# Two fp32 matmuls of zeros in front of each fetch of registers in the count stage

## The chip, the cores and the metric

The kernel runs on one core of a Trainium2 chip. The metric is the device time of one execution in microseconds (us). Each time below is from runs of the whole kernel; the profile is one further execution, taken with the hardware profiler on.

## The reference, cut to what matters

Four graph layers over 3125 nodes of 128 features and 103125 edges sorted by destination. The first two sum messages over edges, and the kernel does that through a matrix of counts (how often does source s feed destination d):

```python
h = relu(layernorm(x))
x = x + L0(h, src, dst)          # gated sum of messages: segment_sum(messages[src], dst), then a GRU cell
x = x + L1(relu(layernorm(x)))   # three rounds of segment_sum(h[src], dst) / counts
x = x + L2(...)                  # mean over neighbours, two linear layers
x = x + L3(...)                  # attention over the edges, then a feed-forward part
```

The change touches only the stage that builds the count matrix, `count_matrix`.

## The kernel before

The edges lie in tiles of 128, one edge in each partition. A *step* is one tile of edges against one window of 5 destinations. For each step TensorE multiplies a 128x128 fp16 one-hot matrix (the low seven bits of the source, `lows`) with a 128x125 fp16 one-hot matrix (the high bits of the source and the destination in its window, `keys`), and adds the product to a slot of 128 columns in PSUM (L762). Both one-hot matrices are made by VectorE (L725), sixteen steps to a chunk, in a ring of three chunks.

Eight windows (8 slots) fill one pair of PSUM banks, and there are four pairs. Eight steps are a *stride*; there are 1431 steps and 179 strides. Which slot a step adds to depends on the data, so the column of each product comes from a register. ScalarE copies one pair of banks to SBUF after each stride (`read_out`, L769): the pair that has the most recently finished windows, again chosen by registers.

TensorE does the following for stride j, in this order in its queue:

- if j is a multiple of `AHEAD` = 3, one fetch of 28 words into registers (`k.values`, L751; the load itself is recorded at L119, the line of the helper): three strides of eight columns, three addresses of the bank pair to clear ahead, one word of padding
- a wait until ScalarE has made the copies up to number j - 2
- two matmuls of zeros into one column each (`clear`, L740), which start a new group on the two banks of the pair that is cleared ahead
- for the first stride of a chunk, a wait for VectorE's chunk
- eight matmuls (L762), the last of which releases ScalarE's next copy and, every second stride, VectorE's next chunk

There are 60 fetches. Each L740 and each L762 matmul has a step of its own in TensorE's sequencer that works out its address from a register (FUSED_REGOPS in the trace). Ahead of the loop, sixteen matmuls with fixed addresses clear all eight banks: eight of 512 columns (L745) and eight of one column (L740, called at L746).

The stage behind begins with fp32 matmuls: transposes of the nodes (L891) and the message product (L885), and then uses the counts.

Of the kernel before, what the change touches and what calls it, by code (L numbers as in the profile page):

```python
# [5 lines left out]
F32 = mybir.dt.float32  # L6
# [9 lines left out]
P = 128  # L16
# [14 lines left out]
AHEAD = 3  # L31
# [637 lines left out]
def load_nodes(k, e, to, loaded):  # L669

    s, full = k.s, (k.s.nb - 1) * P
    e.dma_start(to[:, 0:s.nb - 1, :], k.io["x"][0:full, :].rearrange("(b l) f -> l b f", l=P)).then_inc(*loaded.up(16))
    e.dma_start(to[0:s.last, s.nb - 1, :], k.io["x"][full:s.n, :]).then_inc(*loaded.up(16))
# [5 lines left out]
def count_matrix(k, c, counts, room, nodes, w_nodes, factors):  # L679

    s, w = k.s, k.s.w
    keep, ring, cols = c.KEEP, 3, s.nb * s.w
    wide = STRIDE * w
    per = keep // STRIDE
    chunks = -(-s.csteps // keep)
    with ExitStack() as scope:  # L690
        def sb(name, shape, dt=F32):
            return k.sb(scope, name, shape, dt)
        lows = room.bitcast(F16)[:, 0:ring * keep * P].rearrange("p (r n v i) -> p r n v i", r=ring, n=keep // 2, i=2)
        keys = sb("keys", [P, ring, keep // 2, cols, 2], F16)
        none = sb("none", [P, 512], F16)
        consts, hots, cleared, counted, copied = (k.flag(x) for x in (
            "count_constants", "hots", "cleared", "counted", "copied"))
        loaded, padded, w_loaded = k.flag("nodes_loaded"), k.flag("nodes_padded"), k.flag("message_weights_loaded")
        v, norm = k.flag("count_vector"), Norm(k, scope, nodes, room=factors)

        stats_at, moments_at, root_at, factors_at, rows_at = 4, 29, 64, 38, 90
        assert moments_at == stats_at + s.nb and factors_at < chunks and rows_at + 2 * s.nb < s.strides
        flat = k.psum[:, :, :].rearrange("p b n -> p (b n)")

        with k.nc.Block() as block:
            @block.sync
            def _(e):
                e.wait_ge(padded.sem, padded.at(1))
                load_nodes(k, e, nodes, loaded)
                w_nodes.load(e, w_loaded)  # L710
                e.wait_ge(w_loaded.sem, w_loaded.at(16 * 5))

            @block.vector
            def _(e):
                e.memset(none[:, :], 0.0).then_inc(*consts.up())
                e.memset(nodes[:, s.nb - 1, :], 0.0).then_inc(*padded.up())
                for q in range(chunks):
                    lo, few = q * keep, min(keep, s.csteps + s.csteps % 2 - q * keep)
                    if q >= ring:
                        e.wait_ge(counted.sem, counted.at(min(s.strides, (q - ring + 1) * per)))  # L720
                    for to, table, of in ((lows, c.lows, c.low), (keys, c.keys, c.key)):
                        wide_of = to.shape[3]
                        of_step = of[:, lo:lo + few].rearrange("p (n o i) -> p n o i", o=1, i=2)
                        every = table[:, :, :].rearrange("p (o v) i -> p o v i", o=1)
                        e.tensor_tensor(  # L725
                            to[:, q % ring, 0:few // 2, :, :], every.to_broadcast([P, few // 2, wide_of, 2]),
                            of_step.to_broadcast([P, few // 2, wide_of, 2]), ALU.is_equal).then_inc(*hots.up())
                    if q == stats_at:
                        e.wait_ge(loaded.sem, loaded.at(32))
                    if stats_at <= q < moments_at:  # L730
                        norm.stats_of(e, q - stats_at)
                    if q == moments_at:
                        norm.moments_of(e)
                    if q == factors_at:
                        norm.factors_of(e, v)

            @block.tensor
            def _(e):
                def clear(bank):
                    return e.matmul(bank, none[:, 0:P], none[:, 0:1], start=True, stop=True, skip_group_check=True)  # L740
                words = c.place[0:1, :, :].rearrange("p a b -> p (a b)")
                last_slot = (STRIDE * PAIRS - 1) * SLOT
                e.wait_ge(consts.sem, consts.at(1))
                for i in range(BANKS):
                    e.matmul(k.bank[i], none[:, 0:P], none[:, :], start=True, stop=True, skip_group_check=True)  # L745
                    last = clear(k.bank[i][:, 511:512])  # L746
                last.then_inc(*cleared.up())
                for j in range(s.strides):
                    if j % AHEAD == 0:
                        at = j // AHEAD * c.words  # L750
                        fetched = k.values(ENGINE.PE, words, at, at + c.words, last_slot)  # L751
                    place = fetched[j % AHEAD * STRIDE:(j % AHEAD + 1) * STRIDE]
                    ahead = fetched[AHEAD * STRIDE + j % AHEAD].with_bounds(min_val=0, max_val=(PAIRS - 1) * 1024)
                    if j >= 2:
                        e.wait_ge(copied.sem, copied.at(j - 1))
                    for i in range(2):
                        clear(flat[:, 512 * i + 511:][:, bass.ds(ahead, 1)])
                    if j % per == 0:
                        e.wait_ge(hots.sem, hots.at(2 * (j // per) + 2))
                    for i in range(j * STRIDE, min(s.csteps, (j + 1) * STRIDE)):  # L760
                        hot = (slice(None), i // keep % ring, i % keep // 2, slice(None), i % 2)
                        last = e.matmul(flat[:, bass.ds(place[i - j * STRIDE], cols)], lows[hot], keys[hot], start=False, stop=True,  # L762
                                        skip_group_check=True)
                    last.then_inc(*counted.up())

            @block.scalar
            def _(e):
                def read_out(pair, column, few=STRIDE):
                    return e.activation(  # L769
                        counts[:, :, column].rearrange("p h (a j) -> p h a j", j=w),  # L770
                        pair.rearrange("p b (a n) -> p (b a) n", n=SLOT)[:, 0:few, 0:cols].rearrange(
                            "p a (h j) -> p h a j", j=w), ACT.Copy)
                outs = Registers(k, ENGINE.Activation, c.out[0:1, :], s.strides, (PAIRS << 16) - 1, 8)
                for j in range(s.strides):
                    if j % 8 == 0:
                        out = outs.take(j)
                    pair = (out[j % 8] >> 16).with_bounds(min_val=0, max_val=PAIRS - 1)
                    column = (out[j % 8] & 0xffff).with_bounds(min_val=0, max_val=wide * (s.fills - 2))
                    if j:
                        e.wait_ge(counted.sem, counted.at(j))  # L780
                        e.wait_ge(copied.sem, copied.at(j))
                    else:
                        e.wait_ge(cleared.sem, cleared.at(1))
                    read_out(k.psum[:, bass.ds(2 * pair, 2), :], bass.ds(column, wide)).then_inc(*copied.up())
                    if j == root_at:
                        norm.scalar(e)
                    if rows_at <= j < rows_at + 2 * s.nb and (j - rows_at) % 2 == 0:
                        norm.row(e, nodes[:, (j - rows_at) // 2, :], (j - rows_at) // 2, ACT.Relu)
                e.wait_ge(counted.sem, counted.at(s.strides))
                for fill in range(s.fills - 2, s.fills):  # L790
                    e.wait_ge(copied.sem, copied.at(copied.n))
                    pair = 2 * (fill % PAIRS)
                    few = min(STRIDE, s.windows - fill * STRIDE)
                    read_out(k.psum[:, pair:pair + 2, :],
                                       slice(fill * wide, fill * wide + few * w), few).then_inc(*copied.up())
        k.stage_over()
# [1818 lines left out]
```

## Time and profile before

| | before |
|---|---|
| median of three runs | 2266.26 us (2262.9 to 2266.92) |
| the profiled execution | 2262.0 us, span 2260.2 us |
| count stage in the span | 75.9 to 418.3 us |
| TensorE's mean granted clock | 0.829 of 2.4 GHz |

The span goes from the first to the last instruction in the trace; the execution's own time is 1.8 us longer. PE is TensorE's matmul row, PEld its row of weight loads, ACT ScalarE, DVE VectorE. PEclk is the clock that TensorE was granted: 1.0 is 2.4 GHz and 0.5 is 1.2 GHz. Instructions of the sequencers alone (waits, address steps, register loads) don't count as busy time. The times that a timeline gives are counted from the start of the span.

### The profile page before, as it was taken

The numbers are of one execution on the slowest core, as the hardware profiler recorded it, in microseconds if no ns is written. First come the engines' busy times: TensorE is split into PE (matmuls) and PEld (weight loads), VectorE is DVE, ScalarE is ACT, GpSimd is POOL, SyncE is SP. The second block draws the span as 40 slices with busy tenths as digits, with TensorE's granted clock in tenths as the row PEclk, the third lists the DMA queues.
The fourth block names the chain that finished last, engine by engine and source line by source line (L and its number), as shares of the span: only waits on it lengthen the run. The fifth ranks groups of instructions, "written<-read, shape, count | busy, mean of one in ns | idle before, by whom it ended". The sixth has DMA issues, their size and how long they took to land. (4 is left out here: it accounts for less than half of the span.)

```text
span 2260.2 us, 34196 instructions
## 1 busy us (share of the span) xinstructions
PE 1654.8 (73%) x10041; PEld 1349.7 (60%) x10041; DVE 1508.6 (67%) x3160; ACT 971.5 (43%) x2277; POOL 910.7 (40%) x880
## 2 busy tenths in 40 slices
PE   4566666799799998955676766667767777677756
PEld 2455555555478886734466656656666666666644
DVE  4766666477653242477677777867767767787875
ACT  0355565677355233430234335335335335344535
POOL 1000000000000000027777777777777777777800
PEclk9555555799899999977788899898898897998877
DMA  2100000000124000033343433334333333343211
GB/s 70 60 1 1 1 1 1 8 0 0 29 83 129 26 1 9 1 101 91 87 98 88 96 95 96 89 95 97 88 94 93 94 94 92 94 95 92 61 38 29
DMA packets 134435, 136.88 MB, mean 61 GB/s; under 512 B 28689, under 2 KB 105074, under 8 KB 134258
## 3 DMA queue, kind: packets, MB, share of 16 engines
q0 software_dynamic: 27776, 60.71, 12.4%
q1 hardware_dynamic: 106482, 73.98, 11.6%
q8 instruction: 91, 1.49, 0.3%
q14 instruction: 86, 0.70, 0.1%
HBM read 129.67 MB, written 4.92 MB: 60 GB/s over the span
## 5 line engine op out<-in xcount | busy, mean ns | idle before, releaser
L2024 POOL DMA_INDIRECT rows<-x_l,src x856 | 891.2, 1041 | 290.4 <-issue 260.7
L2092 PE MATMUL psum<-both,node_hot 128*128 128x144 f32 x1712 | 300.5, 330 | 206.9 <-DVE both L2286 181.3
L2092 PEld LDWEIGHTS psum<-both,node_hot 128*128 128x128 f32 x1712 | 261.3, 219 | 233.4 <-issue 202.8
L2039 PE MATMUL psum<-w_e,edges 128*128 128x272 f32 x856 | 322.9, 464 | 53.9 <-DVE z L2199 43.7
L2041 PEld LDWEIGHTS psum<-x_r,hot 128*128 128x128 f32 x1712 | 311.0, 222 | 50.4
L2041 PE MATMUL psum<-x_r,hot 128*128 x1712 | 309.8, 310 | 0.0
L2199 DVE TENSOR_TENSOR z<-psum,rows 128x544 f32<-128x544 f32 x214 | 154.3, 721 | 229.6 <-issue 145.5
L2149 ACT ACTIVATE apart<-iota,minus_rel 128x128 f32<-128x128 f32 x828 | 261.9, 386 | 0.0
L769 ACT ACTIVATE counts<-psum (+1 forms) x181 | 181.5, 1003 | 176.2 <-PE psum L762 112.2
L1118 POOL TENSOR_TENSOR ht<-ht,mix_rows 128x512 f32<-128x512 f32 (+1 forms) x7 | 7.8, 1149 | 596.7 <-ACT mix_rows L1159 596.7
L762 PE MATMUL psum<-keys,x 128*128 128x125 f16 x1431 | 204.0, 284 | 0.0
L1233 PE MATMUL psum<-halves,counts 128*128 128x257 f16 (+1 forms) x1725 | 194.7, 274 | 4.2 <-DVE halves L1386 3.9
L2039 PEld LDWEIGHTS psum<-w_e,edges 128*128 128x128 f32 x856 | 160.1, 227 | 60.1 <-issue 31.9
L725 DVE TENSOR_TENSOR x<-low_table,c_low 128x2048 f16<-128x2048 f16 x90 | 109.6, 1218 | 116.3 <-PE psum L762 114.8
L1233 PEld LDWEIGHTS psum<-halves,counts 128*128 128x128 f16 (+1 forms) x1725 | 169.6, 99 | 29.3 <-DVE halves L1386 4.5
L762 PEld LDWEIGHTS psum<-keys,x 128*128 128x128 f16 x1431 | 148.6, 104 | 25.8 <-issue 2.0
L2304 DVE TENSOR_TENSOR acc<-acc,psum 128x144 f32 x428 | 128.5, 300 | 44.6 <-PE psum L2092 7.5
L2212 DVE TENSOR_REDUCE alpha<-z 128x32 f32<-128x544 f32 x214 | 152.5, 713 | 1.4 <-issue 0.3
L2145 ACT ACTIVATE both<-weight 128x64 f32<-128x64 f32 x214 | 52.9, 247 | 232.1 <-PE psum L2092 229.8
L2205 DVE SCALAR_TENSOR_TENSOR z<-z,att 128x512 f32<-128x512 f32 x214 | 146.6, 685 | 1.1
L2286 DVE TENSOR_TENSOR both<-rows,weight 128x512 f32<-128x512 f32 x214 | 143.9, 680 | 0.2 <-ACT weight L2136 0.2
L740 PE MATMUL psum<-none 128*128 128x1 f16 x366 | 58.8, 184 | 105.6 <-ACT counts L769 97.7
(328 smaller groups left out, 2187.3 us busy)
## 6 DMA issues: line engine op xcount, KB each, us to landing
rel_row<-e_rel_rows SPq DMA_DIRECT2D x107, 256.0 KB
edges<-edge_t SPq DMA_DIRECT2D x428, 32.0 KB
rows<-x_l,src POOLq DMA_INDIRECT x856
edge_part<-edge_t SPq DMA_DIRECT2D x40, 320.0 KB, 3.2
x_r<-x_l SPq DMA_DIRECT2D x1, 1632.0 KB
ht<-x SPq DMA_DIRECT2D x6, 256.0 KB, 2.9
new<-e_new_before SPq DMA_DIRECT2D x12, 128.0 KB
new<-e_new_behind SPq DMA_DIRECT2D x12, 128.0 KB
```

The source lines that it names most:

```text
L762: last = e.matmul(flat[:, bass.ds(place[i - j * STRIDE], cols)], lows[hot], keys[hot], start=False, stop=True, skip_group_check=True)
L769: return e.activation(counts[:, :, column].rearrange("p h (a j) -> p h a j", j=w), pair.rearrange("p b (a n) -> p (b a) n", n=SLOT)[:, 0:f ...
L1233: last = e.matmul(ps, counts[:, i, b * P:b * P + rows], halves[:, i, :], start=i == 0, stop=i == s.nb - 1)
L2024: e.indirect_dma_start(rows[:, g % ring, j * ROW:(j + 1) * ROW], None, k.xl, bass.IndirectOffsetOnAxis(ap=src[:, at:at + 1], axis=0)).then ...
L2039: e.matmul(pair[:, j // 2, :], edges[:, r, :], w_e[:, j:j + 2, :].rearrange("p j f -> p (j f)"), start=True, stop=False)
L2041: final = e.matmul(pair[:, j // 2, j % 2 * ROW:(j % 2 + 1) * ROW], hot[:, two, j * P:(j + 1) * P], node_rows[j // 2], start=False, stop=j ...
L2092: final = e.matmul(to, near_hot[:, at, j, :], both[:, at, j, :], start=j % 2 == 0, stop=j % 2 == 1)
L2149: e.activation(apart[:, u % 2, j, :], iota[:, :], ACT.Abs, bias=minus_rel[:, 4 * u + j:4 * u + j + 1]).then_inc(*far.up())
L2199: e.tensor_tensor(z[:, g % 2, :].rearrange("p (b f) -> p b f", b=2), pair_of(g), rows_at(g).rearrange("p (b f) -> p b f", b=2), ALU.add).t ...
L2205: e.scalar_tensor_tensor(heads, heads, 0.0, att_of(k, 4), ALU.max, ALU.mult).then_inc(*leaky.up())
L2212: e.tensor_reduce(alpha[:, b.two, :, g - b.first, :], z[:, g % 2, :].rearrange("p (v h c) -> p v h c", v=4, h=HEADS), AX.X, ALU.add).then_ ...
L2286: e.tensor_tensor(both[:, at, :, 0:D].rearrange("p v (h c) -> p v h c", c=CH), rows_at(u).rearrange("p (v h c) -> p v h c", v=4, h=HEADS)[ ...
```

## The change

After the eight matmuls of the third stride of each group of three, and so directly in front of the next fetch, TensorE issues two more matmuls. Stationary and moving operand are the tile of zeros `none` (128x512 fp16), read as 128x256 fp32; each has 128x128 weights and 256 columns. They write to the two halves of the first bank of the pair that the third stride has cleared ahead, with `start=False`, so they add zeros. Their columns come from the register `ahead`, which is already loaded. There is none behind the last stride, so 59 pairs of matmuls are added (behind strides 2, 5, ..., 176).

```diff
@@ -738,6 +738,13 @@
             def _(e):
                 def clear(bank):
                     return e.matmul(bank, none[:, 0:P], none[:, 0:1], start=True, stop=True, skip_group_check=True)
+
+                def add_nothing(to):
+
+                    zeros = none[:, :].bitcast(F32)
+                    for i in range(2):
+                        e.matmul(flat[:, 256 * i:][:, bass.ds(to, 256)], zeros[:, 0:P], zeros[:, 0:256], start=False,
+                                 stop=True, skip_group_check=True)
                 words = c.place[0:1, :, :].rearrange("p a b -> p (a b)")
@@ -762,6 +769,8 @@
                         last = e.matmul(flat[:, bass.ds(place[i - j * STRIDE], cols)], lows[hot], keys[hot], start=False, stop=True,
                                         skip_group_check=True)
                     last.then_inc(*counted.up())
+                    if j % AHEAD == AHEAD - 1 and j < s.strides - 1:
+                        add_nothing(ahead)
```

## Rows read from the trace of the kernel before

**Rows 1.** Page: the span, and the granted clock in 40 slices of 56.5 us.

```profile
span 2260.2 us, 34196 instructions
...
PEclk9555555799899999977788899898898897998877
```

**Rows 2.** Windows: the count stage. Length, busy us (instructions) per engine, PEclk, DMA.

```profile
75.90:418.30 342.40, 234.89 (x1805) 187.05 (x1805) 215.57 (x233) 192.07 (x208) 0.00 (x0) 0.50 0.02 6
```

**Rows 3.** Waits in the count stage: total us, times, longest.

```profile
PEld psum L740 <- issue: 116.8, 66, 2.0
DVE x L725 <- PE psum L762: 114.8, 66, 2.3
ACT counts L769 <- PE psum L762: 112.2, 68, 2.2
PE psum L740 <- ACT counts L769: 97.7, 55, 1.9
```

**Rows 4.** The register loads of TensorE: ns min/median/max, first and last start.

```profile
L119 PEldq TENSOR_LOAD <-c_place x60: 1870/1873/2089, 76.0 to 411.9; - x60
```

**Rows 5.** Timeline of weight loads, three strides: start, length of the run, idle before.

```profile
305.90 0.24 PEld L740 LDWEIGHTS psum<-none 128*128 128x128 f16 x2 [1.96 <-issue]
306.16 0.94 PEld L762 LDWEIGHTS psum<-keys,x 128*128 128x128 f16 x8
307.13 0.23 PEld L740 LDWEIGHTS psum<-none 128*128 128x128 f16 x2
...
308.47 0.23 PEld L740 LDWEIGHTS psum<-none 128*128 128x128 f16 x2
308.72 0.98 PEld L762 LDWEIGHTS psum<-keys,x 128*128 128x128 f16 x8
311.66 0.23 PEld L740 LDWEIGHTS psum<-none 128*128 128x128 f16 x2 [1.96 <-issue]
```

**Rows 6.** Timeline of ScalarE over the same strides.

```profile
304.72 1.00 ACT L769 ACTIVATE counts<-psum  x1 [0.35 <-ACT counts L769]
...
307.60 1.01 ACT L769 ACTIVATE counts<-psum  x1 [1.49 <-PE psum L762]
308.96 1.01 ACT L769 ACTIVATE counts<-psum  x1 [0.35 <-PE psum L762]
```

**Rows 7.** Windows around the first fetches, mid-stage, and behind the stage (columns as rows 2).

```profile
82.04:85.44 3.40, 1.51 (x14) 1.07 (x12) 2.87 (x3) 2.37 (x3) 0.00 (x0) 1.00 0.35 94
...
300.00:312.00 12.00, 8.11 (x63) 6.54 (x63) 7.01 (x6) 7.23 (x10) 0.00 (x0) 0.50 0.01 1
418.00:423.30 5.30, 4.09 (x18) 3.72 (x19) 1.42 (x8) 3.15 (x10) 0.00 (x0) 0.50 0.30 80
```

**Rows 8.** Timeline of weight loads in the first two groups of strides.

```profile
79.59 0.76 PEld L762 LDWEIGHTS psum<-keys,x 128*128 128x128 f16 x8
80.31 0.25 PEld L740 LDWEIGHTS psum<-none 128*128 128x128 f16 x2
80.48 0.77 PEld L762 LDWEIGHTS psum<-keys,x 128*128 128x128 f16 x8
...
84.85 0.80 PEld L762 LDWEIGHTS psum<-keys,x 128*128 128x128 f16 x7 [0.16 <-issue]
```

**Rows 9.** The first register load alone.

```profile
L119 PEldq TENSOR_LOAD <-c_place x1: 2089/2089/2089, 76.0 to 76.0; - x1
```

**Rows 10.** Timeline of matmuls around it, the first and the last of the sixteen clears.

```profile
75.91 0.61 PE L745 MATMUL psum<-none 128*128 128x512 f16 x1 [4.93 <-DVE none L715]
...
79.49 0.27 PE L740 MATMUL psum<-none 128*128 128x1 f16 x3
```

**Rows 11.** Timeline of matmuls: fp32 in the stage behind, before and after the clock rises.

```profile
421.53 0.64 PE L885 MATMUL psum<-w_msg,ht 128*128 128x129 f32 x2
...
422.18 0.64 PE L885 MATMUL psum<-w_msg,ht 128*128 128x129 f32 x2
...
423.75 0.39 PE L885 MATMUL psum<-w_msg,ht 128*128 128x129 f32 x2
...
424.09 0.39 PE L885 MATMUL psum<-w_msg,ht 128*128 128x129 f32 x2
```

## The prediction

> **What bounds the kernel now.** I read the page first, for the stages. The clock row stands at half for six slices in a row, 56 to 395 us, and nowhere else for so long [rows 1]. The table of windows says the same of the count stage: 342.4 us at a clock of 0.50, PE busy 234.9, DVE 215.6, ACT 192.1 [rows 2]. No engine is full, so something between them sets the pace.
>
> The waits say who waits. VectorE loses 114.8 us and ScalarE 112.2 us to L762, TensorE's matmuls; so TensorE is the one that the others wait for. TensorE itself loses 116.8 us in front of L740, the first instruction behind a fetch, in 66 waits of up to 2.0 us. By the weight loads it waited for nothing that the trace shows ("issue"); by the matmul row it waited for ScalarE, 97.7 us [rows 3]. The two views of one gap differ, so I looked at the gap itself. Each of the 60 register loads takes 1.873 us [rows 4], and the weight loads stand still for 1.96 us ahead of 305.90 and again ahead of 311.66 [rows 5]. The idle time is the fetch, and the naming of ScalarE is chance: stride j waits for copy j - 2, and ScalarE's copies there are further on. The copy at 304.72 ends at 305.72, but the two ahead of it were the ones needed.
>
> Inside a group of three strides the pace is that of issue. The groups follow each other every (411.9 - 76.0)/59 = 5.69 us [rows 4]. Take off the 1.96 us of the fetch, and 3.73 us are left for 30 pairs of weight load and matmul, 0.124 us for each. Is that the array's time or the sequencer's? Three rows tell. In the first strides, where a queue had built up behind the long clears, a stride took 80.48 - 79.59 = 0.89 us [rows 8]; in mid-stage 307.13 - 305.90 = 1.23 us [rows 5]. The array could go faster even at the half clock. From 82.04 to 85.44 the clock was 1.00 [rows 7], and there seven weight loads of L762 took 0.80 us [rows 8]; with 0.10 us for the last one that is 0.70/6 = 0.117 us from one to the next. At the half clock eight took 0.94 us [rows 5], 0.84/7 = 0.120 us. **Twice the clock, the same pace**: each matmul with an address from a register costs TensorE's sequencer about 0.12 us, and the array waits for it.
>
> So the path of the stage is TensorE's sequencer, in order: one fetch, thirty issues, one fetch. ScalarE needs 1.36 us for a copy (307.60 to 308.96 [rows 6]), 4.08 us for three, and has 1.6 us to spare in a group.
>
> **The change part by part.** It removes nothing and moves nothing but the fetch. It adds 59 times two weight loads and two fp32 matmuls, with an address step each.
>
> *The array's time.* An fp32 block of the next stage (two matmuls of 129 columns and one of 128, 386 columns) took 422.18 - 421.53 = 0.65 us at the half clock and 424.09 - 423.75 = 0.34 us after it rose [rows 11]. For 512 columns that makes, as an estimate, 0.86 us or 0.45 us. It runs beside the fetch: the first load ran from 76.0 for 2.089 us [rows 9] while the sixteen clears were in the array from 75.91 to 79.5 [rows 10]. So a register load doesn't wait for the array, and 0.86 us fit into the 1.96 us gap twice over. Cost nothing; were that cover gone, 59 x 0.86 = 51 us.
>
> *The issue time.* The address of each new matmul comes from a register, as that of a clear does. Two clears take 306.16 - 305.90 = 0.26 us and 308.72 - 308.47 = 0.25 us of the sequencer [rows 5]. The fetch stands behind them in the same queue, so it begins 0.26 us later, and everything behind it. Nothing hides this, as the sequencer is the path: 59 x 0.26 = **+15.3 us**. From above the mean issue says much the same (2 x 0.124 x 59 = 14.6). From below: if one address step serves both, half, 7.7 us. I take the clears, the nearest row.
>
> *The fetch beside a busy array.* The one load that ran beside matmuls took 2.089 us instead of 1.873 [rows 4, 9]. If the matmuls were the cause, each fetch grows by 0.216 us, 12.7 us in all. That load also ran while the stage's inputs came in, so I take nothing and keep 12.7 us for the upper end.
>
> *The clock.* PE's row gets fuller: its idle time in front of each fetch shrinks by some 0.9 us of 1.96. Whether the clock then rises I can't read off a row, since none shows this mix; I give it one half. In the stage it would be worth nothing, by the pace at both clocks above. Matmuls would end some 0.05 us earlier after issue, and nobody on the path waits for that. Behind the stage it could be worth something: from 418.0 to 423.3 the clock was still 0.50 [rows 7] and blocks of 0.65 us ran there that take 0.34 us after the rise [rows 11]. From 420.5 some four blocks, 4 x 0.31 = 1.3 us. I leave it out of the sum and put it to the lower end.
>
> *Those who wait on TensorE.* ScalarE's and VectorE's waits lengthen by the same 0.26 us per group and release nobody sooner. No DMA is added, and no wait.
>
> The Trainium skill has a rule that speaks for the change: "TensorE: Matmul & The Clock Gate", in the section on why this matters for your kernels, advises to keep TensorE busy and without long gaps, because its array then runs at twice the speed; and its section on the 56 ns gap gives the start-to-start of back-to-back matmuls as the columns over 1.2 GHz cold and over 2.4 GHz plus 2.5 ns warm. For 125 columns these are 104 and 55 ns. The trace has 0.120 and 0.117 us here, so by the row the rule's gain isn't on this path; by the rule the pace of a stride would halve.
>
> **The sum.** 2262.0 us for the profiled execution plus 15.3 is 2277.3 us. That execution lies 4.3 us below the median of the three runs, so for a median I add to 2266.3: **2281.5 us**. The bounds that I listed give 2266.3 + 7.7 - 1.3 = 2272.7 at the low end and 2266.3 + 15.3 + 12.7 = 2294.3 at the high end.
>
> **The rivals.**
>
> *Faster: the clock rises and the strides follow it.* If TensorE's pace in a stride were the array's, a stride of 0.89 us would go to about 0.45 us, and a group to 1.96 + 0.26 + 3 x 0.45 = 3.6 us. Then ScalarE becomes the bound with 4.08 us per group: (5.69 - 4.08) x 60 = 97 us saved, 2170 us. It decides as soon as the pace of L762 drops under 0.12 us at the full clock. For it speaks the half clock over the whole stage [rows 2]; against it the 0.117 us at 1.00 [rows 7, 8]. Chance 0.05. This is the skill's rule above, worked out on rows.
>
> *No change: ScalarE paces the gap.* The matmul row names ScalarE for 97.7 us [rows 3]. If its copy really ended the gap, the two new issues would lie inside that wait and cost nothing: 2266 us. For it: the copy that ends at 305.72 is only 0.19 us ahead of the first matmul. Against it: a gap that has the same length at both ends of a group [rows 5] and the length of the load, and ScalarE itself waits 1.49 us for TensorE in each group [rows 6]. Chance 0.06.
>
> *Slower by more: the fetch suffers.* The load takes 2.089 us beside matmuls: 2294 us, chance 0.12. Or it waits for the array after all: 59 x (0.26 + 0.86) = 66 us, 2332 us. The first load speaks against it [rows 9, 10]. Chance 0.05.
>
> *The change doesn't do what it says.* If the zeros leave the clock at 0.50, the forecast is the same, as no term of it hangs on the clock.
>
> **How the numbers follow.** The forecast, one of dispatch alone, has the remaining 0.72. With the slow fetch (0.12) it makes 0.84 between 2272 and 2295 us, and as 2 in 10 may be left out, the range ends there. About 0.2% (4.5 us, the spread of the three runs is 4.0) is what a measurement can tell from no change. Faster by more than that: the 0.05 of that rival, and 0.01 out of the forecast's 0.72 for a clock that carries further behind the stage than I see, 0.06. Within it: 0.06. Slower: 0.71 + 0.12 + 0.05 = 0.88.
>
> **What would show it.** In the profile after: 60 loads that still take 1.87 us, with starts some 5.95 us apart; two fp32 matmuls ahead of each load; the count stage some 358 us long; weight loads of L762 still 0.12 us apart whatever the granted clock. The waits of VectorE and ScalarE on L762 grow by some 15 us each. It would be wrong if L762's pace follows the clock (stage under 300 us), if the load begins only when the zeros end (groups of 6.8 us), or if the stage keeps its 342 us.

## The result and the profile after

The change made the kernel slower: 2278.81 us (median of 10 runs, 2274.39 to 2279.83) against 2265.1 us (median of 10, 2261.94 to 2274.17), a ratio of 1.0054 with a 95% interval of 1.0042 to 1.0066, or 9.5 to 15.0 us; the two medians by themselves lie 13.7 us apart. The profiled execution took 2277.56 us, 15.6 us more than that of before.

First the stage. In the windows of the profile after, the count stage is the row below (length, busy us (instructions) of PE, PEld, DVE, ACT, POOL, PEclk, DMA): 357.5 us, against 342.4 in [rows 2]. The clock rose only to 0.61 on average.

```profile
75.60:433.10 357.50, 338.75 (x2041) 250.28 (x2041) 215.50 (x233) 192.10 (x208) 0.00 (x0) 0.61 0.02 6
```

PE is now busy for 338.75 of 357.5 us, and the stage is longer. A full engine row is no sign of work done: 103.9 us more of matmuls, and not one of them is needed.

The register loads (ns min/median/max, first and last start; PEldq is TensorE's sequencer), which answer to [rows 4]:

```profile
L119 PEldq TENSOR_LOAD <-c_place x60: 1870/1874/2092, 75.6 to 426.7; - x60
```

The load takes what it took. The groups are (426.7 - 75.6)/59 = 5.951 us apart instead of (411.9 - 76.0)/59 = 5.693: 0.258 us more, and 59 x 0.258 = 15.2 us.

The waits of the stage after (total us, times, longest), against [rows 3]:

```profile
DVE x L725 <- PE psum L769: 129.8, 67, 2.6
ACT counts L778 <- PE psum L769: 126.3, 64, 2.4
PEld psum L740 <- issue: 55.3, 60, 1.6
...
PE psum L740 <- ACT counts L778: 6.7, 8, 1.2
```

L769 and L778 are the L762 and L769 of before. VectorE waits 15.0 us more for TensorE and ScalarE 14.1 us more. TensorE's own idle time in front of L740 falls from 116.8 to 55.3 us, because zeros fill the gap. Whoever reads the idle time of TensorE alone sees a gain; those who wait on it see the loss.

Inside one group, the timelines of the weight loads and of the matmuls (start, length, idle before), against [rows 5]:

```profile
306.74 0.94 PEld L769 LDWEIGHTS psum<-keys,x 128*128 128x128 f16 x8
307.69 1.35 PEld L746 LDWEIGHTS psum<-none 128*128 128x128 f32 x4
310.04 0.23 PEld L740 LDWEIGHTS psum<-none 128*128 128x128 f16 x2 [0.99 <-issue]
310.28 0.96 PEld L769 LDWEIGHTS psum<-keys,x 128*128 128x128 f16 x8
```

```profile
307.70 2.07 PE L746 MATMUL psum<-none 128*128 128x256 f32 x4
310.04 0.31 PE L740 MATMUL psum<-none 128*128 128x1 f16 x2 [0.28 <-issue]
```

The two matmuls of the program are four instructions in the array, and in this group they fill the gap down to 0.28 us. The smallest gap that the 59 pairs leave is 0.15 us, so the cover was nearly used up, but it held.

Last, the stage behind. The matmuls that answer to [rows 11]:

```profile
436.45 0.64 PE L894 MATMUL psum<-w_msg,ht 128*128 128x129 f32 x2
...
437.09 0.64 PE L894 MATMUL psum<-w_msg,ht 128*128 128x129 f32 x2
...
439.65 0.39 PE L894 MATMUL psum<-w_msg,ht 128*128 128x129 f32 x2
```

421.53 has become 436.45: everything behind the stage starts 14.9 us later. The clock rose there between 439.46 and 439.65, some 6.4 us after the stage; before, it was 5.0.

### The profile page after: what moved, and what is told of

It is laid out like the page before. It is cut to its first block and busy times, and to the rows that moved or that the text cites. A ratio compares the mean times of both kernels' runs of the same rounds, so it can differ in the third digit from the quotient of the medians.

```text
span 2275.8 us, 34786 instructions
## 1 busy us (share of the span) xinstructions
PE 1756.4 (77%) x10277; PEld 1411.6 (62%) x10277; DVE 1509.6 (66%) x3160; ACT 971.6 (43%) x2277; POOL 908.9 (40%) x880
## 5 line engine op out<-in xcount | busy, mean ns | idle before, releaser
L778 ACT ACTIVATE counts<-psum (+1 forms) x181 | 181.5, 1003 | 191.4 <-PE psum L769 126.3
L769 PE MATMUL psum<-keys,x 128*128 128x125 f16 x1431 | 201.9, 270 | 0.2
L769 PEld LDWEIGHTS psum<-keys,x 128*128 128x128 f16 x1431 | 145.8, 102 | 29.4 <-issue 2.3
L2130 ACT ACTIVATE line<-psum 1x128 f32<-1x128 f32 (+2 forms) x30 | 7.5, 249 | 300.7 <-PE psum L2065 300.7
```

Of the source, the lines that this page charges most:

```text
L778: return e.activation(counts[:, :, column].rearrange("p h (a j) -> p h a j", j=w), pair.rearrange("p b (a n) -> p (b a) n", n=SLOT)[:, 0:f ...
```

## The experiments

Ten kernels stand beside each other here: before, after and eight variants. The table has the distance of the groups as (last start - first start)/59 of the 60 loads, from rows like the one above, and the ratio to the kernel before.

| kernel | group, us | more than before | address steps added | PEclk, 80 to 420 us | ratio (95% interval) |
|---|---|---|---|---|---|
| before | 5.693 | | | 0.51 | |
| after | 5.951 | 0.258 | 2 | 0.62 | 1.0054 (1.0042 to 1.0066) |
| one column each | 5.944 | 0.251 | 2 | 0.51 | 1.0059 (1.0045 to 1.0073) |
| one matmul | 5.819 | 0.126 | 1 | 0.51 | 1.0030 (1.0018 to 1.0041) |
| 384 columns each | 5.949 | 0.256 | 2 | 0.89 | 1.0064 (1.0045 to 1.0083) |
| fp16 zeros | 5.946 | 0.253 | 2 | 0.51 | 1.0046 (1.0031 to 1.0061) |
| four of 128 columns | 6.217 | 0.524 | 4 | 0.59 | 1.0122 (1.0102 to 1.0142) |
| zeros behind the fetch | 5.946 | 0.253 | 2 | 0.68 | 1.0050 (1.0035 to 1.0065) |
| fetch of 27 words | 6.151 | 0.458 | 0 | 0.51 | 1.0128 (1.0114 to 1.0143) |
| packed columns | 6.508 | 0.815 | see there | 0.50 | 1.0214 (1.0194 to 1.0234) |

### One column each: the same issues, less of the array's time

```diff
-                        e.matmul(flat[:, 256 * i:][:, bass.ds(to, 256)], zeros[:, 0:P], zeros[:, 0:256], start=False,
+                        e.matmul(flat[:, 256 * i:][:, bass.ds(to, 1)], zeros[:, 0:P], zeros[:, 0:1], start=False,
```

> The change, with one column instead of 256 in each of the two fp32 matmuls of zeros: the same issues, hardly any time of the array. Dispatch theory (the sequencer's time for the two address-computed matmuls is the whole cost): groups of three strides 5.94 us apart as with the change (5.68 without), the whole 13 to 15 us over the kernel before. Array theory (the zeros' 1.7 us in the array delay what follows): groups back near 5.7 us, the whole within 4 us of before. Clock theory (a clock that is raised in parts of the stage gives something back): the clock stays at 0.50 in the stage, and the cost is larger than that of the change by what the clock gave.

The loads:

```profile
L119 PEldq TENSOR_LOAD <-c_place x60: 1870/1874/2083, 76.1 to 426.8; - x60
```

The zeros of one group in the matmul row (start, length):

```profile
307.86 1.01 PE L746 MATMUL psum<-none 128*128 128x1 f32 x4
```

5.944 us, within 0.007 us of the change. The zeros still take 1.01 us of the row (their four fp32 weight loads alone 0.93), more than the expectation's "hardly any time"; but half of the 2.07 us is gone and the cost is not. The array's time is no part of the cost. The clock stayed at 0.51 and the ratio is that of the change, so the partly higher clock of the change gave nothing back that shows.

### One matmul instead of two

```diff
-                    for i in range(2):
+                    for i in range(1):
```

> The change with the first of the two fp32 matmuls alone, still 256 columns. Dispatch theory: half the cost, groups 5.81 us apart, the whole 6 to 8 us over before. Array theory: the array's time falls to 0.85 us, far inside the fetch, so the groups should come back to 5.68 us.

```profile
L119 PEldq TENSOR_LOAD <-c_place x60: 1869/1872/2080, 77.8 to 421.1; - x60
```

0.126 us more in a group, half of 0.258. The cost goes with the number of issues.

### 384 columns: more of the array's time than the fetch covers

```diff
-        none = sb("none", [P, 512], F16)
+        none = sb("none", [P, 768], F16)
...
-                        e.matmul(flat[:, 256 * i:][:, bass.ds(to, 256)], zeros[:, 0:P], zeros[:, 0:256], start=False,
+                        e.matmul(flat[:, 512 * i:][:, bass.ds(to, 384)], zeros[:, 0:P], zeros[:, 0:384], start=False,
```

> The change with 384 columns in each matmul (half of each bank of the pair plus half again, one matmul for each bank), from a tile of zeros half as large again: one and a half times the array's time, 2.56 us at the half clock, more than the fetch's 1.96 us. Dispatch theory: groups still 5.94 us apart, since the sequencer goes on issuing into the queue while the array finishes; the whole 13 to 15 us over before. Array theory: 2.56 us minus the cover is some 0.6 us more in each group, 6.5 us apart, the whole about 49 us over before. Clock theory: the granted clock in the stage goes well above the 0.62 of the change; by the dispatch theory that gives nothing.

The loads, the windows of the stage and of a stretch at the full clock, the weight loads in it, and the zeros of two groups, the first at a mixed clock and the second at the full one:

```profile
L119 PEldq TENSOR_LOAD <-c_place x60: 1871/1874/2095, 75.3 to 426.3; - x60
```

```profile
80.00:420.00 340.00, 316.72 (x1954) 214.92 (x1951) 209.23 (x226) 184.19 (x201) 0.00 (x0) 0.89 0.01 4
...
316.90:320.00 3.10, 3.10 (x23) 2.38 (x23) 1.77 (x2) 2.41 (x4) 0.00 (x0) 1.00 0.00 0
```

```profile
317.12 0.94 PEld L769 LDWEIGHTS psum<-keys,x 128*128 128x128 f16 x8
318.08 0.22 PEld L740 LDWEIGHTS psum<-none 128*128 128x128 f16 x2
```

```profile
313.43 2.51 PE L746 MATMUL psum<-none 128*128 128x384 f32 x4
...
319.30 1.55 PE L746 MATMUL psum<-none 128*128 128x384 f32 x4
```

This is the run that settles the question of the clock. It was granted 0.89 over the stage, and the groups are 5.949 us apart, as with the change and as with 0.51 in the kernel of one column. At a clock of 1.00, eight weight loads take 0.94 us, which is what eight took at 0.50 in [rows 5]. The warm clock is there and nobody on the path can use it. Where the clock was full, the zeros fit into the fetch after all; in 23 of the 59 groups they outlasted it and the next clear followed them without a gap.

### fp16 zeros: one array instruction for each matmul

```diff
-                    zeros = none[:, :].bitcast(F32)
+                    zeros = none[:, :]
```

> The change with the zeros read as fp16 instead of fp32, two matmuls of 128x256: the same two address steps, but each matmul is one instruction of the array instead of two, and the array's time falls from 1.7 us to about 0.43 us at the half clock. Dispatch theory: groups 5.93 to 5.95 us apart as with the change, the whole 12 to 15 us over before; if each of the array's instructions costs the sequencer something of its own, somewhat less, 5.90 us. Array theory: near 5.75 us.

```profile
L119 PEldq TENSOR_LOAD <-c_place x60: 1870/1874/2077, 76.0 to 426.8; - x60
```

5.946 us. Two instructions of the array where the change has four, and the same cost: it is the address step with its issue that counts, not the number of pieces that the array makes of it. The whole came out 10.4 us over before by the ratio, under the 12 to 15 expected; its interval reaches from 7.0 to 13.8.

### Four matmuls of 128 columns

```diff
-                    for i in range(2):
-                        e.matmul(flat[:, 256 * i:][:, bass.ds(to, 256)], zeros[:, 0:P], zeros[:, 0:256], start=False,
+                    for i in range(4):
+                        e.matmul(flat[:, 128 * i:][:, bass.ds(to, 128)], zeros[:, 0:P], zeros[:, 0:128], start=False,
```

> The change with four fp32 matmuls of 128 columns instead of two of 256: the same columns, twice the address steps. Dispatch theory: twice the cost, groups 5.68 + 0.51 = 6.19 us apart, the whole 27 to 30 us over before. Array theory: the cost of the change, 5.94 us.

```profile
L119 PEldq TENSOR_LOAD <-c_place x60: 1870/1872/2077, 75.4 to 442.2; - x60
```

0.524 us more in a group for four issues, 0.131 each, with the same number of columns as the change. Doubled issues, doubled cost.

The runs count matmuls with an address step each, so by themselves they don't tell the step from the matmul. The kernel before does: its sixteen clears with fixed addresses stand in front of the first fetch in the same queue, the first of them starts at 75.91 [rows 10] and the fetch at 76.0 [rows 9]. Sixteen matmuls with fixed addresses held the sequencer up by less than 0.1 us in all, one with an address from a register by 0.13. (They followed a wait of 4.93 us; zeros with fixed addresses inside the loop were not tried.)

### Zeros behind the fetch: no cover

```diff
                     if j % AHEAD == 0:
                         ...
+                    if j % AHEAD == 0 and j:
+                        add_nothing(ahead)
...
-                    if j % AHEAD == AHEAD - 1 and j < s.strides - 1:
-                        add_nothing(ahead)
```

> The change with the two matmuls of zeros behind the fetch instead of in front of it (same addresses: the register that the stride before used). The array now begins them when the next group's strides are already being issued, with nothing to cover them: 1.7 us at the half clock in front of the first stride. Dispatch theory: groups still 5.94 us apart, as the sequencer issues on into the queue; the array works the backlog off at 0.89 us a stride against 1.23 us of issue, and only ScalarE and VectorE see the group's first strides later. The whole 13 to 15 us over before. The price that the prediction named for zeros without cover, by the time that the array really takes: 59 x (0.26 + 1.7) = 116 us over before, groups 7.6 us apart.

The loads, and the timeline of the matmuls in two groups; L746 are the zeros, L771 the steps:

```profile
L119 PEldq TENSOR_LOAD <-c_place x60: 1871/1874/2078, 75.8 to 426.6; - x60
```

```profile
305.91 1.00 PE L771 MATMUL psum<-keys,x 128*128 128x125 f16 x8
306.71 0.23 PE L740 MATMUL psum<-none 128*128 128x1 f16 x2
306.80 0.72 PE L771 MATMUL psum<-keys,x 128*128 128x125 f16 x8
307.36 0.19 PE L740 MATMUL psum<-none 128*128 128x1 f16 x2
307.41 0.64 PE L771 MATMUL psum<-keys,x 128*128 128x125 f16 x8
309.78 1.46 PE L746 MATMUL psum<-none 128*128 128x256 f32 x4 [1.73 <-issue]
```

Here the zeros stand in front of each group's strides, and still the groups are 5.946 us apart. The strides queue up behind the zeros, and with a queue the array runs at its own pace: 306.80 - 305.91 = 0.89 us for a stride, then 307.41 - 306.80 = 0.61 us as the clock rises. From one L771 to the next that is 0.105 us at the half clock and 0.060 at the full one. The issue of the next group has not been held up. So the fetch was not even needed as a cover, and the 51 us that the prediction named for lost cover were wrong: the queue of TensorE is a cover too. The whole came out 11.3 us over before by the ratio (7.9 to 14.7), a little under the 13 to 15 expected.

### A fetch of 27 words instead of 28

```diff
-                        fetched = k.values(ENGINE.PE, words, at, at + c.words, last_slot)
+                        fetched = k.values(ENGINE.PE, words, at, at + AHEAD * (STRIDE + 1), last_slot)
```

> The kernel before with one thing changed: each fetch reads the 27 words that are used and not the one word of padding. It tells whether the fetch lies on the path by its words. 1.873 us for 28 words in TensorE's queue and 0.547 us for 8 in ScalarE's make 0.066 us a word. If the fetch's length is on the path: groups 5.68 - 0.067 = 5.62 us apart, the whole 4 us under before. If ScalarE paces the gap: no difference.

```profile
L119 PEldq TENSOR_LOAD <-c_place x60: 2338/2341/2577, 75.4 to 438.3; - x60
```

The expectation missed: leaving out the word of padding made the load 0.468 us longer, not 0.067 us shorter. What it was meant to tell it still tells, with the sign turned: 0.468 us on the load came back as 0.458 us on the group. The fetch is on the path with its whole length, and ScalarE doesn't pace the gap.

### Packed columns: an attempt at a better version

```diff
-                    place = fetched[j % AHEAD * STRIDE:(j % AHEAD + 1) * STRIDE]
+                    place = [half.with_bounds(min_val=0, max_val=last_slot)
+                             for x in fetched[j % AHEAD * IN_BANK:(j % AHEAD + 1) * IN_BANK]
+                             for half in (x & 0xffff, x >> 16)]
```

> The kernel before, without any zeros, with two columns packed into each word of the table: 16 words a fetch instead of 28, taken apart by a mask or a shift in the address step of each matmul. 27 words took 2.341 us and 28 took 1.873, which reads as six or seven accesses of four words at 0.267 us each and one access for each word that is left over. If so, 16 words take 1.07 us, 0.80 us less in each of 60 fetches. The other side: the longer address step. If it stays at 0.12 us a matmul, groups 4.88 us apart and the whole 48 us under before; if each mask or shift costs 0.035 us, as the separate steps in ScalarE's queue take, 24 x 0.035 = 0.84 us eat it up and the time is that of before; if more, slower. The fetch and the address steps together set the pace in each case.

The loads, the sequencer's steps of the eight matmuls, and the weight loads of one stride:

```profile
L119 PEldq TENSOR_LOAD <-c_place x60: 1101/1105/1291, 75.9 to 459.9; - x60
```

```profile
L769 PEldq FUSED_REGOPS  x1431: 42/42/84, 78.2 to 464.2; - x179
...
L769 PEldq ALU_OP  x716: 32/32/42, 78.1 to 464.1; - x179
```

```profile
305.55 1.36 PEld L769 LDWEIGHTS psum<-keys,x 128*128 128x128 f16 x8
306.93 0.23 PEld L745 LDWEIGHTS psum<-none 128*128 128x128 f16 x2
```

The load fell to 1.105 us, near the 1.07 worked out, 0.77 us less. But each mask is a step of its own (716 of them, one for every second matmul), and eight weight loads take 1.36 us instead of 0.94. The group grew by 0.815 us: 1.58 us more of address steps, 0.066 us for each of 24 matmuls, twice the 0.032 us that would have broken even. By the weight loads' starts in the trace, a matmul with a mask comes 0.213 us after the one before it and one with a shift 0.152 us, against 0.115 us in the kernel before (medians). It is slower, and it says the same as the zeros do: in this stage a microsecond of TensorE's sequencer is a microsecond of the kernel, whatever the array does. No run here beat the kernel before.

## Why the prediction was right, and where it wasn't

*What bounds the stage.* Right. The pace is issue, and the fetch belongs to it. The 27 words show the second, and the 384 columns at a clock of 0.89 the first.

*The issue time, +15.3 us.* The term held: 59 x 0.258 = 15.2 us by the loads, 14.9 us by the start of the stage behind. One matmul, two and four cost 0.126, 0.258 and 0.524 us.

*The whole.* 2281.5 us were forecast and 2278.81 measured. The difference by the ratio is 12.2 us with an interval of 9.5 to 15.0, so the forecast's 15.3 lies just above it. Of the 2.7 us between the two medians 1.2 come from the base, as the median of three runs was 2266.3 and that of ten 2265.1. The profiles of before and after put 14.9 of their 15.6 us in front of the next stage. Spans of kernels with an equal stage scatter: the fp16 zeros and the zeros behind the fetch have groups of 5.946 us each, and their profiled spans are 2271.0 and 2279.9 us. That scatter arises behind the stage. Whether the two or three microseconds between 15 and 12 are more than it stays open.

*The array's time, 0.86 us at the half clock.* Mis-sized by two. I read an x2 of the fp32 rows behind the stage as two matmuls, but one fp32 matmul of the program is two instructions there. Four instructions of 256 columns took from 307.70 to 309.77, and 1.7 us of it, by 0.43 us from one start to the next, is the array's time. Had it mattered, the forecast would have been wrong; it was put at nothing because of its cover, and that held, by 0.15 us at the least and not twice over. But the forecast didn't hang on it: the price of lost cover was wrong altogether, as the zeros behind the fetch and the 23 uncovered groups of the 384 columns show.

*The fetch beside a busy array.* At most 12.7 us were kept for it, and it is nothing: the median load is 1.874 us with zeros of 1, 256 or 384 columns. Only the first load of each kernel is 0.2 us longer than the median; why, the runs leave open. It stands beside the same sixteen clears in all of them, so they can't tell. That ScalarE's first load in the kernel before, at 75.5, also takes 0.747 us where the next ones take 0.547 speaks against the array.

*The clock.* The chance of one half that it rises had no clear answer: 0.62, in pieces. That it gives nothing in the stage was right; the 1.3 us that it might give behind it did not come. The stage ended at the half clock, and the rise came 6.3 us behind the first matmul of the next stage instead of 5.0. That is not shown to be the zeros' doing: in the other kernels it came after 5.6 to 7.5 us, and the two without zeros have 7.5 (27 words) and 5.9 (packed columns).

The Trainium skill's advice to keep TensorE busy ("TensorE: Matmul & The Clock Gate", on why this matters for your kernels) agrees with the trace for the clock: 0.89 with 384 columns, though only 0.62 with the change. That the pace of matmuls follows (the Trainium skill, same page, on the 56 ns gap) agrees with the trace where a queue stands in front of the array, 0.105 us at the half clock and 0.060 at the full one in the group at 305.91 of the zeros behind the fetch, and not where the sequencer feeds it one by one, 0.120 and 0.117 us.

## What to carry to other kernels

Before you warm up TensorE, find out whether the array or its sequencer sets the pace: compare the distance from one weight load to the next at both granted clocks, or in a stretch with a queue and in one without. If the distance is the same at both clocks, or shorter where a queue stands, the sequencer sets the pace. Then each added instruction with an address from a register costs its issue (0.13 us here), however well its work in the array is hidden, and a gain would have to come from fewer or cheaper address steps and shorter register loads; no run here reached one. A filler that makes an engine's row look full moves the waiting to the engines that depend on it.

## What the runs showed of the hardware

A register load doesn't cost by the word. TensorE's loads took 1.873 us for 28 words and 1.105 for 16, and in a later stage of the kernel before 0.591 for 8 and 0.335 for 4: 0.256 us for each four words and some 0.08 us beside. But 27 words took 2.341 us. A reading that fits is that each word left over from the fours costs nearly as much as four, (2.341 - 0.08 - 6 x 0.256)/3 = 0.24 us, and ScalarE's last fetch in the count stage fits too, 0.709 us for 3 words where 8 take 0.547; no run was made to test it. The padding to a multiple of four in the kernel saves 0.47 us on each fetch.

A shift is folded into the address step, which then takes 0.073 us instead of 0.037 in the trace; a mask became a separate step of the sequencer, 0.032 us long there and 0.098 us in its effect (0.213 - 0.115), against 0.037 for the shift (0.152 - 0.115).
